# Three attention maxima moved on VectorE, and TensorE products with zero at its waits, in a pipelined four-stage network

## The chip, the cores and the metric

One core of one Trainium2 chip. The metric is device time in microseconds (us) of one execution of the program; lower is better.

## The reference, cut to what matters

`x` holds 128 graphs ("blocks") of 128 nodes with 128 features. Four stages follow each other, each added to `x` behind a layer norm; `adj` holds the neighbours within a block, `edge_index` 524,288 edges between all 16,384 nodes.

```python
x = x + gnn0(norm(x), adj)            # dense graph attention in each block
x = x + ffn0(norm(x), edge_index)     # sparse attention over the edges scores 4 experts, top 2 mixed
x = x + gnn1(norm(x), adj)            # transformer layer, 8 heads of 16, masked by adj:
#   s    = where(allowed, (q * scale) @ k.T, -inf)        per block and head, 128 x 128
#   attn = softmax(s); ctx = attn @ v; then Wo, norm, relu MLP of width 512, norm
x = x + ffn1(norm(x))                 # shared expert + top 2 of 8 experts, width 512
```

The softmax of gnn1 takes each row's maximum over the keys, head by head, before the exponential. The change touches where these maxima are taken in time, and nothing of what they are.

## The kernel before, in words

All engines run programs written by hand, with semaphores between them; each engine works off its own list strictly in its written order. P is 128, Q is 4, a chunk is Q blocks, and there are 32 chunks.

The program has these parts in time. First the sort of the edges and gnn0, to about 1,500 us. Then **the turns**, a software pipeline over the chunks, to about 4,700 us: turn i takes the edges of chunk i (G), the mixing of experts and the attention of chunk i-1 (D), the rest of the attention layer of chunk i-2 (E), its MLP for chunk i-3 (F), and the shared expert and routing of chunk i-4 (H). `each_iteration` writes four turns out, loops over pairs of turns, and writes the last ones out. Then the routed experts, tile by tile, and the final sum.

In a turn the edge work comes in **groups** of 9 columns of 128 edges. There are 256 groups in all. Each of the four blocks of a chunk has a `first_group(q)`, written out, and `other_groups(q)`, a loop over the rest. On TensorE one `group` is: wait for VectorE's one-hot columns, `dstscore` (line 1115, 27 small products into `psG`), wait for VectorE's values ("parts"), `sums_of` (line 1132, 9 products into `p5`). On VectorE a `group` is lines 1752 to 1767: it needs TensorE's `dstscore` of that group, a buffer of the ring that SyncE fills, and rows that ScalarE loads (`load_row_dst`, lines 810 and 811).

The attention of one block q goes: `scores(q)` on TensorE (lines 1165 and 1167, into `pS`); `greatest(q)` on VectorE (line 1785, the row maxima of all 8 heads, step "max"); `exp(q)` on ScalarE (line 853, 8 activations); `probs_T` on TensorE (line 1174, transposes, in halves a and b) with a ScalarE copy behind each (line 695); `context(q)` on TensorE (line 1179) and on VectorE (lines 1790 and 1791). `probs_and_scores(q)` waits for exp(q), turns half a, makes scores(q+1) and turns half b. Since the scores have one buffer, scores(q+1) must wait for exp(q), and exp(q) for max(q).

What stands around the maxima on VectorE in the second half of a turn, in order: first_group(2); max 0; F: add and layer-norm moments (lines 1864 to 1866, 1447, 1451), which wait for ScalarE's "n2"; H: add the shared expert (line 1870), which waits for TensorE's "down" (line 1310); other_groups(2); E: `a1` (line 1875) and its moments; `newton` (lines 1431 to 1439) and the two shifts "norm3" and "norm1" (line 1879); max 1; first_group(3); context 0; max 2; other_groups(3); context 1; max 3. ScalarE has, in the same stretch: exp 0; its groups of block 2; copies of probabilities; F: normalise to `xr` (line 826, needs "norm3") and store it (line 930); exp 1; first_group(3); copies; E: normalise `a1` (needs "norm1"); exp 2; other_groups(3); copies; exp 3.

`p5` is a 2 KB bank of 512 fp32 columns. `sums` is its first 240. Nothing reads columns 256 to 511 in the turns.

Of the kernel before, what the change touches and what calls it, by code (L numbers as in the profile page):

```python
# [15 lines left out]
P = 128  # L16
Q = 4
T = Q * P
# [69 lines left out]
def program(nc, a, NB, NE):  # L88
# [35 lines left out]
    with ExitStack() as ctx:  # L124
# [61 lines left out]
        onesb = sb("onesb", [P, P], BF16)  # L186
        zerob = sb("zerob", [P, 64], BF16)
# [130 lines left out]
        p5 = psum("p5", [P, T])  # L318
# [369 lines left out]
        def _(act):  # L688
# [3 lines left out]
            def copy(steps, i, name, dst, src, *waits):  # L692
                for st, what in waits:
                    act.wait_ge(st.sem, st.at(i, what))
                act.activation(dst, src, ACT.Copy).then_inc(steps.sem, 1)  # L695
# [133 lines left out]
            def iteration(i, G, D, E, F, H):  # L829
# [15 lines left out]
                def other_groups(q):  # L845
                    if G:
                        with act.Fori(bounds[q] + 1, bounds[q + 1]) as g:
                            group(g)

                def exp(q):  # L850
                    act.wait_ge(VD.sem, VD.at(d, f"max{q}"))
                    for k in range(H1):
                        m = act.activation(pexp[:, k, :], pS[:, k, :], ACT.Exp, bias=nmax[:, q, k:k + 1])  # L853
                    m.then_inc(AD.sem, 1)

                def probs_T(steps, c, half, by, bank):
                    k = 4 * "ab".index(half[-1])
                    copy(steps, c, half, PTs[:, k:k + 4, :], bank.rearrange("p (h i) -> p h i", h=4), (by, half))
# [63 lines left out]
                if D:  # L922
                    probs_T(AD, d, "PT0a", TD, pT)
                    probs_T(AD, d, "PT0b", TD, pT)
                if F:
                    act.wait_ge(VF.sem, VF.at(f_, "norm3"))
                    act.wait_ge(xrow_out, 16 + 16 * f_)
                    normalised(AF, f_, "xr", xr, lambda q: X[:, bass.ds(f_ * Q + q, 1), :].rearrange("p o f -> p (o f)"), 2)
                    act.wait_ge(AF.sem, AF.at(f_, "xr"))
                    act.dma_start(by_block[:, bass.ds(f_ * Q + DUMMIES, Q), 0:P], xr.rearrange("p (q f) -> p q f", q=Q)).then_inc(xrow_out, 16)  # L930
                if D:
                    exp(1)
                first_group(3)
                if D:
                    probs_T(AD, d, "PT1a", TD, pT)
# [3 lines left out]
                    normalised(AE2, e, "n1", a1, lambda q: a1[:, q * P:(q + 1) * P], 3)  # L939
                if F:  # L940
                    copy(AF, f_, "xT3", xTb[:, :], pB0[:, :], (TF, "xT3"))
                if D:
                    exp(2)
                other_groups(3)
                if D:
                    probs_T(AD, d, "PT2a", TD, pT)
                    probs_T(AD, d, "PT2b", TD, pT)
                    exp(3)
# [26 lines left out]
        def _(pe):  # L975
# [49 lines left out]
            for i in range(NCH + 2):  # L1025
# [42 lines left out]
                if A:  # L1068
# [3 lines left out]
                    for q in qs:  # L1072
                        pe.matmul(p4[:, q * P:(q + 1) * P], bufA[:, q * P:(q + 1) * P], w["g_a2"], start=False, stop=False,
                                  skip_group_check=True)
# [47 lines left out]
            pe.wait_ge(d_split, 1)  # L1122
            dstscore(0, block_of(0)).then_inc(TG.sem, TG.n)

            def iteration(i, G, D, E, F, H):
                d, e, f_, h = i - 1, i - 2, i - 3, i - 4
                bounds = [first_of(pe, i, 0)] if G else []
# [9 lines left out]
                def group(g, q, first=False):  # L1137
                    block = block_of(g + 1)
                    pe.wait_ge(VG.sem, VG.at(g - 1, "OT_after_next"))
                    dstscore(g + 1, block).then_inc(TG.sem, 2 if first else 1)  # L1140
                    if not first:
                        pe.wait_ge(VG.sem, VG.at(g - 1, "parts"))
                        sums_of(g - 1, q).then_inc(TG.sem, 1)

# [9 lines left out]
                def other_groups(q):  # L1154
                    if G:
                        if q == 0 and D:
                            pe.wait_ge(VD.sem, VD.at(d, "agg"))
                        pe.matmul(sums[:, q * 3 * VW:(q + 1) * 3 * VW], onesb[:, :], zerob[:, 0:3 * VW], start=True, stop=False, skip_group_check=True)
                        with pe.Fori(bounds[q] + 1, bounds[q + 1]) as g:
                            group(g, q)  # L1160

                def scores(q):
                    for k in range(2):
# [20 lines left out]
                              skip_group_check=True)  # L1184

                def probs_and_scores(q):
                    pe.wait_ge(AD.sem, AD.at(d, f"exp{q}"))
                    probs_T(TD, f"PT{q}a", pT)
                    scores(q + 1)
                    pe.wait_ge(AD.sem, AD.at(d, f"PT{q}a"))  # L1190
                    probs_T(TD, f"PT{q}b", pT)
# [142 lines left out]
                if F:  # L1334
                    pe.wait_ge(AF.sem, AF.at(f_, "xT3"))
                    for q in qs:
                        m = pe.matmul(pB0[:, q * E1:(q + 1) * E1], xTb[:, q * P:(q + 1) * P], w["m_Wr"][:, :], start=True, stop=True)
                    m.then_inc(TF.sem, 1)

            each_iteration(pe, iteration)  # L1340

# [27 lines left out]
        def _(vec):  # L1369
# [74 lines left out]
            def moments(chain, src, to):  # L1444
                vec.sem_inc(passed, 1)
                for q in qs:
                    chain.count(vec.bn_stats(bst[:, q, :], src(q)))
                chain.wait(vec)
                vec.sem_inc(passed, 1)
                for q in qs:  # L1450
                    chain.count(vec.bn_aggr(to[:, q, :], bst[:, q, :]))
                chain.wait(vec)
# [282 lines left out]
            def iteration(i, G, D, E, F, H):  # L1735
# [38 lines left out]
                def other_groups(q):  # L1774
                    if G:
                        vec.sem_inc(passed, 1)
                        with vec.Fori(bounds[q] + 1, bounds[q + 1]) as g:
                            group(g)
# [4 lines left out]
                def greatest(q):  # L1783
                    vec.wait_ge(TD.sem, TD.at(d, f"sc{q}"))
                    sig(VD, d, f"max{q}", vec.tensor_reduce(nmax[:, q, :], pS[:, :, :], AX, ALU.max, negate=True))  # L1785

                def context(steps, chain, c, q, by):
                    cx = ctxp.rearrange("p (h f) -> p h f", h=H1)
                    vec.wait_ge(by.sem, by.at(c, f"ctx{q}"))
                    do(chain, vec.reciprocal(cden[:, :], cx[:, :, HD]))  # L1790
                    sig(steps, c, f"ctx{q}", vec.tensor_tensor(ctxs[:, q * P:(q + 1) * P].rearrange("p (h f) -> p h f", h=H1), cx[:, :, 0:HD],  # L1791
                                                              cden[:, :].unsqueeze(2).broadcast_to([P, H1, HD]), ALU.mult))
# [63 lines left out]
                if H:  # L1856
                    slots(h)
                first_group(2)
                if D:
                    greatest(0)  # L1860
                if F:
                    vec.wait_ge(AF.sem, AF.at(f_, "n2"))
                    a2q = a2.rearrange("p (q f) -> p q f", q=Q)
                    do(cF, vec.tensor_tensor(a2q, a2q, w["a_g2"][:, :].unsqueeze(1).broadcast_to([P, Q, P]), ALU.mult))
                    do(cF, vec.tensor_tensor(at_chunk(f_), at_chunk(f_), a2q, ALU.add))
                    do(cF, vec.tensor_tensor(at_chunk(f_), at_chunk(f_), w["a_b2"][:, :].unsqueeze(1).broadcast_to([P, Q, P]), ALU.add))
                    moments(cF, lambda q: at_block(f_, q), mv_two[:, 0:Q, :])
                if H:
                    vec.wait_ge(TH.sem, TH.at(h, "down"))
                    sig(VH, h, "shared", vec.tensor_tensor(at_chunk(h), cols(pB0), at_chunk(h), ALU.add))  # L1870
                other_groups(2)
                if E:
                    vec.wait_ge(TE2.sem, TE2.at(e, "attn"))
                    vec.wait_ge(AE2.sem, AE2.at(e, "res"))
                    sig(VE, e, "a1", vec.tensor_tensor(a1[:, :], pB1[:, :], res[:, :], ALU.add))
                    moments(cE, lambda q: a1[:, q * P:(q + 1) * P], mv_two[:, Q:2 * Q, :])
                if E or F:
                    newton(cN, mv_two[:, :, 1], nb_two[:, 0, :], nb_two[:, 1, :], nb_two[:, 2, :], nbi_two[:, :], rs_two[:, :])
                    shift = lambda k: vec.scalar_tensor_tensor(nbias[2 + k], mv_two[:, k * Q:(k + 1) * Q, 0], -1.0, rs[2 + k], ALU.mult, ALU.mult)
                    if F:  # L1880
                        sig(VF, f_, "norm3", shift(0))
                    if E:
                        sig(VE, e, "norm1", shift(1))
                if D:
                    greatest(1)
                first_group(3)
                if D:
                    context(VD, cD, d, 0, TD)
                    greatest(2)
                other_groups(3)  # L1890
                if D:
                    context(VD, cD, d, 1, TD)
                if E:
                    vec.wait_ge(AE2.sem, AE2.at(e, "n1"))
# [119 lines left out]
```

## Time and profile before

| | us |
|---|---|
| median of 3 runs (5562.02 to 5573.74) | 5562.12 |
| profiled execution, its own time | 5563.39 |
| its span, first to last instruction | 5561.7 |

| engine | busy us | share of the span |
|---|---|---|
| TensorE, matmuls (PE) | 4239.6 | 76% |
| VectorE (DVE) | 3556.5 | 64% |
| ScalarE (ACT) | 2184.4 | 39% |
| GpSimd (POOL) | 2699.4 | 49% |

Busy is the union of an engine's instructions in time. PE is matmuls and PEld weight loads, which run beside them. The granted clock is TensorE's, as a share of full speed: 1.00 is 2.4 GHz and 0.50 is 1.2 GHz, its two levels; a mean between them tells how long each was granted. "Issue" is time in which an engine waited for nothing that the profile shows. A line number is that of the kernel before.

### The profile page before, as it was taken

To read this page: it belongs to the slowest core of one execution; us is meant where nothing else is said; L and a number is where in the kernel's file an instruction comes from. 1 tells how busy PE (TensorE), PEld (TensorE's weight loads), DVE (VectorE), ACT (ScalarE), POOL (GpSimd) and SP (SyncE) were. 2 spreads that over 40 slices of the span, in tenths; PEclk is the share of its full clock that TensorE was granted. 3 is DMA by queue.
4 is the path that set the end of the run, shared out by engine and by line. 5 is a ranking of instruction groups with operands and counts; after the bars stand their busy time and mean duration, and the time that the engine had idled before them with its cause. 6 is when DMAs were issued, how large, how long until landed. Compare 5 with 4: busy or idle time off the path is not lost.

```text
span 5561.7 us, 110311 instructions
## 1 busy us (share of the span) xinstructions
PE 4239.6 (76%) x26354; PEld 2997.3 (54%) x26418; DVE 3556.5 (64%) x9822; ACT 2184.4 (39%) x4483; POOL 2699.4 (49%) x2719
## 2 busy tenths in 40 slices
PE   1777777777337888888888888888888887159993
PEld 1555555555225566656566565656656565137772
DVE  8898878887546767676766767676676764102223
ACT  1555555554202344334333433434343344024441
POOL 0000000000277777777667566766676637755552
PEclk8888878888656777777777777777777777579997
DMA  3010000010533333333333333333333322244447
GB/s 114 31 36 31 31 35 29 31 36 27 98 59 64 69 65 71 62 70 63 62 64 63 68 61 69 62 67 61 63 68 63 68 53 82 80 123 140 139 140 229
DMA packets 461605, 395.62 MB, mean 71 GB/s; under 512 B 136734, under 2 KB 361838, under 8 KB 460542
## 3 DMA queue, kind: packets, MB, share of 16 engines
q1 hardware_dynamic: 236478, 183.37, 11.3%
q0 software_dynamic: 86656, 68.38, 11.2%
q10 hardware_dynamic: 137920, 137.36, 8.7%
q8 instruction: 244, 4.00, 0.3%
q14 instruction: 307, 2.51, 0.2%
HBM read 259.90 MB, written 96.50 MB: 64 GB/s over the span
## 4 chain that ended last, share of the span: by engine, by line
PE 38%; DVE 29%; issue 15%; POOL 7%; ACT 5%; DVEq 4%; DMA 2%; ACTq 1%; SPq 0%; POOLq 0%
PE p L1363 5%; PE pS L1167 4%; DVE spare L1404 4%; POOL columns L653 4%; PE pS L1009 3%; POOL xslot L668 3%; PE psG L1356 2%; PE pS L1356 2%; PE p L1132 2%; PE p L1021 2%; DVE X L1845 2%; PE psG L1115 2%; PE p L1179 1%; PE p L985 1%; PE p L1174 1%
## 5 line engine op out<-in xcount | busy, mean ns | idle before, releaser
L653 POOL DMA_INDIRECT columns<-node_rows,spare x2048 | 2095.1, 1023 | 771.8 <-issue 767.8
L1404 DVE TENSOR_TENSOR spare<-spare 128x2048 f32<-128x2048 f32 (+1 forms) x442 | 748.9, 1745 | 33.7 <-ACT spare L703 27.1
L617 POOL PARTITION_ALL_REDUCE gmall<-gmx x1 | 2.3, 2312 | 1395.8 <-DVE gmx L1591 1395.8
L1115 PE MATMUL psG<-dm,words 128*128 x6939 | 326.9, 170 | 178.4 <-DVE words L1695 107.0
L1132 PE MATMUL p<-spare,Og 128*128 x2304 | 378.4, 212 | 63.7 <-DVE spare L1767 34.4
L1115 PEld LDWEIGHTS psG<-dm,words 128*128 (+1 forms) x6939 | 290.1, 100 | 246.1 <-issue 221.5
L679 POOL DMA_INDIRECT yrows<-big,small x288 | 282.8, 982 | 270.5 <-DVE sm L1948 198.2
L695 ACT ACTIVATE spare<-p 128x512 f32<-128x512 f32 x256 | 153.0, 598 | 663.3 <-PE p L1174 629.5
L1179 PE MATMUL p<-vext,spare 128*128 128x17 f32 x2048 | 348.2, 317 | 75.3 <-DVE bufC L1791 42.3
L1179 PEld LDWEIGHTS p<-vext,spare 128*128 128x128 f32 x2048 | 341.7, 260 | 106.0 <-issue 105.4
L1690 DVE SCALAR_TENSOR_TENSOR Og<-ring_dst,pair_base,iota_rel 128x1152 bf16 x256 | 363.6, 1420 | 14.0 <-issue 14.0
L1132 PEld LDWEIGHTS p<-spare,Og 128*128 x2304 | 228.5, 99 | 206.1 <-issue 80.1
L668 POOL DMA_INDIRECT xslot<-spare x256 | 253.6, 990 | 160.5 <-issue 80.7
L853 ACT ACTIVATE big<-pS,nmax 128x128 f32<-128x128 f32 x1024 | 278.2, 383 | 129.1 <-DVE nmax L1785 108.6
L1785 DVE TENSOR_REDUCE nmax<-pS 128x8 f32<-128x1024 f32 x128 | 156.8, 1225 | 250.8 <-PE pS L1167 247.2
L1752 DVE TENSOR_TENSOR pairw<-ring,psG 128x72 f32 x256 | 59.7, 233 | 388.4 <-SPq L527 130.0
L1954 DVE TENSOR_TENSOR big<-p,small 128x512 f32<-128x512 f32 x72 | 49.8, 692 | 401.3 <-PE p L1363 401.3
L1009 PE MATMUL pS<-xTb,big 128*128 128x512 f32 x512 | 276.5, 668 | 0.0
L1363 PE MATMUL p<-spare,hid 128*128 128x128 f32 x2304 | 269.0, 275 | 0.0
L1021 PE MATMUL p<-big,hid 128*128 128x128 f32 x2048 | 263.1, 282 | 0.0
L1363 PEld LDWEIGHTS p<-spare,hid 128*128 128x128 f32 x2304 | 262.9, 192 | 0.0
L1021 PEld LDWEIGHTS p<-big,hid 128*128 128x128 f32 x2048 | 238.7, 192 | 29.2 <-issue 29.2
(441 smaller groups left out, 8742.4 us busy)
## 6 DMA issues: line engine op xcount, KB each, us to landing
spare<-dst_line ACTq DMA_DIRECT2D x259, 288.0 KB
spare<-in_m_W SPq DMA_DIRECT2D x148, 256.0 KB, 2.9
expert_rows<-yb SPq DMA_DIRECT2D x32, 1024.0 KB, 4.3
columns<-node_rows,spare POOLq DMA_INDIRECT x2048
yb<-expert_rows ACTq DMA_DIRECT2D x32, 1024.0 KB
ring<-columns SPq DMA_DIRECT2D x256, 126.0 KB
columns<-xslot SPq DMA_DIRECT2D x74, 264.0 KB, 3.3
spare<-yrows SPq DMA_DIRECT2D x32, 512.0 KB, 8.8
```

Source lines behind the costliest of these rows:

```text
L653: pool.indirect_dma_start(out=columns[:, k, :], out_offset=None, in_=node_rows, in_offset=bass.IndirectOffsetOnAxis(ap=gidx[:, k:k + 1], a ...
L668: pool.indirect_dma_start(out=xslot, out_offset=bass.IndirectOffsetOnAxis(ap=row[:, ROW + o:ROW + o + 1].bitcast(U32), axis=0), in_=row[:, ...
L679: pool.indirect_dma_start(out=yrows, out_offset=bass.IndirectOffsetOnAxis(ap=dest[h][:, q:q + 1], axis=0), in_=yst[h][:, q, :], in_offset= ...
L853: m = act.activation(pexp[:, k, :], pS[:, k, :], ACT.Exp, bias=nmax[:, q, k:k + 1])
L1009: pe.matmul(pS[:, 4 * f:4 * f + 4, :], w["f_W1"][:, e, f, :], xTb[:, :], start=True, stop=True).then_inc(TE.sem, 1)
L1021: m = pe.matmul(p7[:, q * P:(q + 1) * P], hid[:, f, q * P:(q + 1) * P], w["f_W2"][:, e, f, :], start=False, stop=(f == 1), skip_group_chec ...
L1115: m = pe.matmul(d8[:, bass.ds(g % 2, 1), k * 8:(k + 1) * 8].rearrange("p o f -> p (o f)"), OT[:, bass.ds(g % 2, 1), k * P:(k + 1) * P].rea ...
L1132: m = pe.matmul(sums[:, q * 3 * VW:(q + 1) * 3 * VW], og(g)[:, k, :], values[:, :, :, k, :].rearrange("p o s f -> p (o s) f"), start=False ...
L1179: m = pe.matmul(ctxp[:, head * (HD + 1):(head + 1) * (HD + 1)], PTs[:, head, :], vext[:, q, head, :], start=True, stop=True)
L1363: m = pe.matmul(out[:, q * P:(q + 1) * P], hid1[:, f, q * P:(q + 1) * P], tile_W2[h][:, f, :], start=(f == 0 and q == 0), stop=(f == FC - ...
L1404: m = vec.tensor_tensor(y[o], x[0], x[1], op)
L1690: return vec.scalar_tensor_tensor(Og[:, bass.ds(g % OGS, 1), :, :].rearrange("p o k e -> p (o k) e"), dst, pair_base[:, bass.ds(g >> 1, 1) ...
```

## The change: what it does

On VectorE max 0 goes behind F's moments, max 1 ahead of `newton` and the shifts, and max 2 behind other_groups(3). On ScalarE exp 1 goes ahead of F's normalise and its store, and exp 2 behind other_groups(3). On TensorE a new function issues products of a bf16 matrix of ones with 256 columns of zeros, accumulated into the unread half of `p5`: one between the two halves of each group, three behind each group of the loops, three ahead of each wait for exp 0, 1 and 2, and six at a turn's end.

```diff
@@ ScalarE, iteration @@
                     probs_T(AD, d, "PT0b", TD, pT)
+                    exp(1)
                 if F:
...
                     act.dma_start(by_block[:, bass.ds(f_ * Q + DUMMIES, Q), 0:P], xr.rearrange("p (q f) -> p q f", q=Q)).then_inc(xrow_out, 16)
-                if D:
-                    exp(1)
                 first_group(3)
...
+                other_groups(3)
                 if D:
                     exp(2)
-                other_groups(3)
-                if D:
                     probs_T(AD, d, "PT2a", TD, pT)
@@ TensorE @@
+            def idle_products(n):
+
+                for _ in range(n):
+                    pe.matmul(p5[:, T // 2:T], onesb[:, :], zerob[:, :].unsqueeze(1).broadcast_to([P, 4, 64]), start=False, stop=False, skip_group_check=True)
+
...
                     if not first:
+                        idle_products(1)
                         pe.wait_ge(VG.sem, VG.at(g - 1, "parts"))
                         sums_of(g - 1, q).then_inc(TG.sem, 1)
...
                         with pe.Fori(bounds[q] + 1, bounds[q + 1]) as g:
                             group(g, q)
+                            idle_products(3)
...
                 def probs_and_scores(q):
+                    if G:
+                        idle_products(3)
                     pe.wait_ge(AD.sem, AD.at(d, f"exp{q}"))
...
                     m.then_inc(TF.sem, 1)
+                if G:
+                    idle_products(6)
@@ VectorE, iteration @@
                 first_group(2)
-                if D:
-                    greatest(0)
                 if F:
...
                     moments(cF, lambda q: at_block(f_, q), mv_two[:, 0:Q, :])
+                if D:
+                    greatest(0)
                 if H:
...
                     moments(cE, lambda q: a1[:, q * P:(q + 1) * P], mv_two[:, Q:2 * Q, :])
+                if D:
+                    greatest(1)
                 if E or F:
                     newton(...)
...
-                if D:
-                    greatest(1)
                 first_group(3)
                 if D:
                     context(VD, cD, d, 0, TD)
-                    greatest(2)
                 other_groups(3)
                 if D:
+                    greatest(2)
                     context(VD, cD, d, 1, TD)
```

## Rows read from the trace of the kernel before

**Rows 1.** Stretches of the turns, and the last stage: us, busy by engine, clock, DMA.
```profile
core 0: us, PE busy (x) PEld busy (x) DVE busy (x) ACT busy (x) POOL busy (x), PEclk, DMA share, GB/s
2650.00:3650.00 1000.00, 860.63 (x5751) 600.83 (x5760) 702.24 (x2374) 397.52 (x865) 669.08 (x670) 0.74 0.35 64
4950.00:5450.00 500.00, 500.00 (x2960) 368.53 (x2960) 102.74 (x469) 217.16 (x336) 264.04 (x270) 1.00 0.48 140
```

**Rows 2.** Two source lines of VectorE: count, ns minimum/median/maximum, first and last start.
```profile
L1797 DVE TENSOR_REDUCE ones_zero<-p x32: 399/401/408, 1615.9 to 4588.2; 128x80 f32<-128x240 f32 x32
...
L1690 DVE SCALAR_TENSOR_TENSOR Og<-ring_dst,pair_base,iota_rel x256: 1404/1419/1477, 1521.0 to 4577.9; 128x1152 bf16 x128
```

**Rows 3.** The chain that ended last, by engine over the whole span.
```profile
PE 38%; DVE 29%; issue 15%; POOL 7%; ACT 5%; DVEq 4%; DMA 2%; ACTq 1%; SPq 0%; POOLq 0%
```

**Rows 4.** Stretches of 3 us within one turn, columns as in the first group.
```profile
3012.00:3015.00 3.00, 2.67 (x13) 2.56 (x13) 1.84 (x5) 2.31 (x9) 2.39 (x3) 0.50 0.42 98
3018.00:3021.00 3.00, 3.00 (x6) 1.09 (x5) 0.00 (x0) 0.00 (x0) 2.39 (x3) 0.52 0.79 118
3021.00:3024.00 3.00, 2.89 (x45) 2.32 (x43) 1.65 (x3) 2.43 (x6) 2.15 (x3) 1.00 0.21 13
```

**Rows 5.** TensorE in order of time: start, us, what, [idle before, releaser].
```profile
3011.08 3.59 PE L1179 MATMUL p<-vext,spare 128*128 128x17 f32 x16 [0.77 <-issue]
3015.78 1.12 PE L1174 MATMUL p<-ident,big 128*128 128x128 f32 x4 [1.11 <-ACT big L853]
3016.69 0.63 PE L1165 MATMUL pS<-parts,far_ident 128*128 128x512 bf16 x1
3017.11 1.92 PE L1167 MATMUL pS<-big,xT 128*128 128x512 f32 x2
...
3020.93 0.60 PE L1174 MATMUL p<-ident,big 128*128 128x128 f32 x4
...
3027.90 1.09 PE L1174 MATMUL p<-ident,big 128*128 128x128 f32 x4
...
3035.87 1.79 PE L1115 MATMUL psG<-dm,words 128*128 x27 [2.37 <-issue]
...
3082.55 2.07 PE L1283 MATMUL pS<-a_Wqkv,xT 128*128 128x128 f32 x8 [0.20 <-issue]
...
3086.80 0.82 PE L1115 MATMUL psG<-dm,words 128*128 x27
...
3104.38 0.38 PE L1165 MATMUL pS<-parts,far_ident 128*128 128x512 bf16 x1
3104.59 1.02 PE L1167 MATMUL pS<-big,xT 128*128 128x512 f32 x2
...
3106.52 0.60 PE L1174 MATMUL p<-ident,big 128*128 128x128 f32 x4
```

**Rows 6.** VectorE and ScalarE in order of time, the same turn.
```profile
3008.35 0.23 DVE L1431 TENSOR_SCALAR nb_two<-mv_two 128x8 f32<-128x8 f32 x1
3011.32 1.22 DVE L1785 TENSOR_REDUCE nmax<-pS 128x8 f32<-128x1024 f32 x1
3021.14 1.23 DVE L1785 TENSOR_REDUCE nmax<-pS 128x8 f32<-128x1024 f32 x1 [3.21 <-PE pS L1167]
3096.30 1.23 DVE L1785 TENSOR_REDUCE nmax<-pS 128x8 f32<-128x1024 f32 x1 [2.26 <-PE pS L1167]
3101.60 0.69 DVE L1870 TENSOR_TENSOR X<-p,X 128x512 f32 x1 [0.23 <-DVE mv_two L1451]
...
3024.08 2.16 ACT L853 ACTIVATE big<-pS,nmax 128x128 f32<-128x128 f32 x8
```

**Rows 7.** Whom TensorE waited for, 2400 to 4400 us: total us, times, longest.
```profile
PE p L1174 <- ACT big L853: 38.0, 21, 2.6
PE psG L1115 <- issue: 32.6, 26, 3.4
PE p L1132 <- DVE spare L1767: 17.8, 20, 1.1
```

## The prediction

> **What bounds the kernel now.** I read the stretches of time first. In the turns TensorE is busy 860.63 of 1000 us, at a granted clock of 0.74; in the last stage it is busy all the time, at 1.00 [rows 1]. VectorE is busy 702.24 of 1000. A mean of 0.74 over levels 0.50 and 1.00 is full speed 48% of the time. Then the length of a turn: 32 sums from 1615.9 to 4588.2 us are 31 steps of 95.9 us, and 256 one-hot rows over 32 turns are 8 groups a turn [rows 2]. The turns hold 32 x 95.9 = 3,069 of the 5,562 us; the sort ahead of them and the experts behind them are not touched.
>
> The chain that ended last is TensorE for 38% and VectorE for 29%, with 15% of issue [rows 3]. So neither engine is the bound: they hand over to each other. In order of time [rows 5, 6] the hand-overs are scores, maximum, exponential, transposes, the next scores. The longest wait for ScalarE is there: the transposes of block 1 start at 3015.78, behind 1.11 us of idle, because exp 1 stands behind F's normalise, and max 1 (3011.32) behind `newton` (begun 3008.35). Over 2000 us TensorE waited 38.0 us for exponentials, that is 1.8 us a turn (2000 / 95.9 = 20.9 turns), and 17.8 us for parts, 0.9 a turn [rows 7].
>
> Last the clock [rows 4]: at 3018 to 3021 TensorE is busy 3.00 of 3.00 us at 0.52, at 3021 to 3024 at 1.00. In front of the slow stretch stands the context, 16 products of 17 columns in 3.59 us, and the wait; wide products follow at half speed until the clock comes back. A set of scores with its start to the next transposes takes 4.24 us there (3016.69 to 3020.93) and 2.14 us at full clock (3104.38 to 3106.52) [rows 5].
>
> **The change part by part, for one full turn.**
>
> *Number and price of the products.* One in each of 8 groups, three behind each of the 4 groups of the loops, three ahead of exp 0, 1 and 2, six at the end: 8 + 12 + 9 + 6 = 35. The trace has no product of 256 columns. The bf16 one of 512 columns lets the next begin 0.42 us later at half clock (3016.69 to 3017.11) and 0.21 us later at full (3104.38 to 3104.59) [rows 5]; half the columns, an estimate from these, are 0.21 and 0.105 us, at a clock of 0.74 about 0.16 us. So 35 x 0.16 = 5.6 us a turn; below nothing if a wait takes them all, above 35 x 0.21 = 7.4 us.
>
> *What hides them.* The six at the turn's end (0.96 us) lie in the idle 2.37 us ahead of the next group [rows 5]: nothing. The eight inside groups cost 1.3 us; 0.9 us a turn is waited there anyway, but not in every group, so 0.5 us is hidden. The three behind block 0's group (0.48 us) lie where VectorE runs its long mixing chain: nothing. The other 3.6 us lie on TensorE's own work: behind the groups of blocks 1, 2 and 3, and ahead of exp 0 and 2, whose exponentials were in time (exp 2 ends at 3026.24, its transposes start at 3027.90 [rows 5, 6]). Those ahead of exp 1 would have been hidden in the 1.11 us, but the move below takes that wait away. Cost: 3.6 us x 32 = 115 us.
>
> *Max 1 and exp 1 earlier.* Max 1 comes where `newton` began, 3008.35 for 3011.32, if its scores are there: the transposes behind them are at 3106.52 in the next turn, against 3108 for VectorE, so just. Exp 1 no longer waits for F's normalise. It ends near 3012.2, before TensorE ends its context (3014.67). The wait goes: up to 1.8 us a turn [rows 7], 58 us. F's and E's shifts come one maximum (1.22 us) later; TensorE turns `xr` only behind the transposes at 3020.93 [rows 5], some 5 us after it is ready. No cost.
>
> *Max 0 later.* It fills 2.26 us of VectorE idle with F's work [rows 6], and starts some 1.4 us later; exp 0 is then ready near 3101.3, before its transposes at 3103.9. The shared expert's add (3101.60) now waits for TensorE's product instead, which ends about 0.5 us before that. Gain 0.5 us x 32 = 16 us; bound from both sides 0 to 2.26 us a turn.
>
> *Max 2 and exp 2 later.* VectorE's 3.21 us wait at 3021.14 [rows 6] is filled with a group, 4.8 us with its lead. Max 2 then ends near 3024.1 for 3022.4, exp 2 near 3026.7, ahead of 3027.90. ScalarE's group goes ahead of exp 2: one row load more in its queue, none on the path. The group's buffer comes free earlier, but VectorE waited little for the ring in these turns. I take 0; if TensorE runs its context at full clock and comes 1.6 us earlier, the exponential is late by up to 0.4 us (13 us in all).
>
> *The clock.* This decides. Work on the path at half clock in this turn: three of four sets of scores (2.1 us more each), V, K and Q (3082.55 to 3086.80 is 4.25 us, 2.1 at full, an estimate), and four rounds of transposes (0.4 us more each, from the starts in [rows 5]): 3 x 2.1 + 2.1 + 1.6 = 10.0 us. Bounds of the gain: nothing, and 10.0 x 32 = 320 us. The products put wide work where thin work stood: inside the groups, ahead of and behind the context. They cannot make the context wide, so the fall behind it stays in most turns; what they can do is end it sooner or carry full clock over a group. I take a third, 3.4 us a turn, as two stretches of about 3 us like those of [rows 4] done at full instead of half: 110 us. The granted clock of the turns would then be 0.77 to 0.78.
>
> Here a rule speaks against the change. The slow row of [rows 4] has no idle at all, so idle alone does not explain the clock. The Trainium skill, TensorE: Matmul & The Clock Gate, "Why this matters for your kernels", tells to avoid idle gaps of TensorE between bursts of products, and puts the fall of the clock down to them; by that rule the short waits here never were its cause, the term of 110 us is nothing, and the sum is 115 - 74 = 41 us slower.
>
> *Sum*: +115 - 58 - 16 - 110 = -69 us. The span 5561.7 becomes 5493, the profiled execution's own time 5563.4 becomes 5494; the median of the three runs lies 1.3 us below that execution, so I say 5494.
>
> **The rivals.**
>
> *A. The products are pure cost* (slower). Place: the five places on TensorE's own work. Price 115 us against 74 from the moves: 5563 + 41 = 5604. It decides once the clock gives back less than 41 us, 1.3 us a turn. For it: the fall behind the context stays, and at half clock each product costs 0.21. Against it: full clock comes back after wide work, which products are.
>
> *B. They cancel*: a clock gain of 1.3 us a turn, 5562. For it: both terms are near each other in size and follow the same products.
>
> *C. The clock stays up.* Two thirds of the 10.0 us come back, 6.7 x 32 = 214 us: 5563 + 41 - 214 = 5390. For it: a stretch that stays at full brings the next work nearer, and full clock came back behind dense work. Against it: 62% of the chain is not TensorE [rows 3], and VectorE's mixing chain of over 25 us a turn gets no shorter.
>
> *D. The moves do nothing*, as the products fill the very wait they open: 58 of the 74 us fall away, 5552 with my clock term. For it: exp 1's transposes come behind 7 more products since TensorE's last wait. It is inside the range.
>
> **How the numbers follow.** Forecast (with D) 0.44, own range 5440 to 5552; A 0.26; B 0.12; C 0.18. Faster by over 0.2% (11 us, about what a measurement of this kernel can tell from no change) is the forecast and C: 0.62; within 0.2% B: 0.12; slower A: 0.26. The upper end takes in A, 5605. The lower takes in C: 5390. What lies outside, a clock gain of over two thirds, or none with all products at 0.21 us, I give 2 in 10.
>
> **What would show it.** Right: clock of the turns 0.77 or more; turns of about 93.7 us; no wait of line 1174 for exponentials; the 2.26 and 3.21 us ahead of the maxima on VectorE gone; product rows of 0.1 to 0.2 us; sums and scores no later within the turn. Wrong: clock still 0.74 with products between busy rows (A); waits of line 1174 under exp 2 or exp 0 (a moved maximum is late); VectorE's adds at line 1870 waiting for TensorE by more than before. My largest doubt is the third taken for the clock, which no row of before can give.

## The result, and the profile after

The changed kernel is slower: median 5616.55 us (three runs, 5616.51 to 5625.12) against 5562.12. The ratio is 1.0096, 95% interval 1.0072 to 1.012. The forecast was 5494 us; 5616.55 lies above its range (5390 to 5605) and on the side of rival A. The profiled execution took 5625.12 us, its span is 5623.5.

A stretch of the turns, to be held against [rows 1] (same columns):

```profile
2650.00:3650.00 1000.00, 886.81 (x6018) 621.27 (x6027) 682.22 (x2294) 394.25 (x861) 671.78 (x663) 0.76 0.34 63
```

The clock rose, 0.76 for 0.74, and TensorE is busier, 887 for 861 us. VectorE does less in the same time: the turns are slower. The first and last starts of VectorE's sum say by how much. The second row below is the added products, 1,110 of them; both are source lines as in [rows 2]:

```profile
L1806 DVE TENSOR_REDUCE ones_zero<-p x32: 397/400/408, 1616.7 to 4649.5; 128x80 f32<-128x240 f32 x32
...
L1126 PE MATMUL p<-zerob,onesb x1110: 269/273/421, 1522.9 to 4648.3; 128*128 128x256 bf16 x185
```

A turn is (4649.5 - 1616.7) / 31 = 97.8 us for 95.9; 31 steps of 1.95 us more are 60 us, all but 2 us of what the two profiled spans differ by (5623.5 and 5561.7). Whom TensorE waited for, 2400 to 4400 us, as in [rows 7]:

```profile
PE psG L1113 <- issue: 46.4, 31, 4.2
PE p L1179 <- ACT spare L695: 24.8, 18, 1.6
...
PE p L1179 <- ACT big L853: 1.2, 1, 1.2
```

(Line 1179 is the transposes, 1174 before; 1113 is `dstscore`.) The wait for exponentials is gone, 38.0 us to 1.2, as forecast. A new one stands in its place: the second half of the transposes waits 24.8 us for ScalarE's copy of the first half, line 695. The kernel before has no such wait in that stretch. ScalarE in order of time shows why. First the kernel before, then the changed one, in the same part of a turn:

```profile
3011.21 1.65 ACT L826 ACTIVATE spare<-X,nbias_two,rs_two 128x128 f32 x4 [2.45 <-DVE nbias_two L1879]
3013.02 0.41 ACTq L930 DMA_DIRECT2D xrows<-spare  x1
3013.55 2.18 ACT L853 ACTIVATE big<-pS,nmax 128x128 f32<-128x128 f32 x8 [0.69 <-ACT spare L826]
3015.33 0.35 ACTq L811 DMA_DIRECT2D spare<-dst_line  x1
3016.93 0.60 ACT L695 ACTIVATE spare<-p 128x512 f32<-128x512 f32 x1 [1.21 <-PE p L1174]
```

```profile
3145.11 2.18 ACT L853 ACTIVATE big<-pS,nmax 128x128 f32<-128x128 f32 x8 [2.18 <-DVE nmax L1794]
3148.19 1.65 ACT L826 ACTIVATE spare<-X,nbias_two,rs_two 128x128 f32 x4 [0.89 <-DVE nbias_two L1890]
3150.00 0.42 ACTq L931 DMA_DIRECT2D xrows<-spare  x1
3152.31 0.35 ACTq L811 DMA_DIRECT2D spare<-dst_line  x1
3153.39 0.60 ACT L695 ACTIVATE spare<-p 128x512 f32<-128x512 f32 x1 [3.55 <-DVE spare L1776]
```

Before, the copy ran as soon as its transposes were done. Now the exponential comes first, but the copy stands behind F's normalise (which waits for "norm3", itself one maximum later on VectorE), its store, and first_group(3)'s row load, 2.31 us behind the store in both kernels. The profile puts the copy's idle time down to VectorE, whose semaphore the row load needs; but the trace has that semaphore there at once, and ScalarE's queue at work between the store and the copy, with register instructions and two table reads (0.59 and 0.29 us) around the load. TensorE in order of time, the same stretch of the changed kernel:

```profile
3148.36 1.06 PE L1179 MATMUL p<-ident,big 128*128 128x128 f32 x4
...
3154.04 0.66 PE L1179 MATMUL p<-ident,big 128*128 128x128 f32 x4 [1.43 <-ACT spare L695]
```

The transposes that it copies started at 3148.36; the copy ran 5.0 us later. VectorE waits more than before in two places, for the rows that ScalarE loads (8.3 us in the same stretch of the kernel before) and, in its add, for TensorE (no such wait before):

```profile
DVE words L1704 <- DMA spare<-dst_line: 41.8, 34, 2.2
...
DVE X L1879 <- PE p L1317: 40.6, 20, 3.3
```

The wait for rows is not the work of max 1 and exp 1: it is 2.5 us where they alone are moved, and 21.1 where max 2 and exp 2 alone are (both runs stand below).

Where in a turn the time goes: starts on TensorE behind the turn's VectorE sum, each a mean over 23 turns (the seventh to the 29th), worked out from the instructions in order of time; the last column is the mean step from sum to sum, over 31.

| us behind the sum | scores 0 | scores 1 | scores 2 | scores 3 | router | turn |
|---|---|---|---|---|---|---|
| before | 49.18 | 60.74 | 74.17 | 84.68 | 88.09 | 95.88 |
| changed | 48.69 | 61.00 | 71.13 | 85.66 | 89.87 | 97.83 |
| products_only | 49.36 | 61.96 | 75.23 | 84.87 | 88.41 | 96.24 |
| one_only | 49.17 | 61.09 | 71.45 | 85.73 | 89.95 | 97.78 |
| one_xr | 49.31 | 60.78 | 72.30 | 83.42 | 87.00 | 94.95 |
| one_xr_products | 48.91 | 61.23 | 71.20 | 82.15 | 85.31 | 93.48 |

The changed kernel has scores 2 forward by 3.04 us, and loses 4.02 us between scores 2 and scores 3 (14.53 us for 10.51) and 0.80 from there to the router.

What TensorE does in the two stretches between the starts of scores 1, 2 and 3, over the same 23 turns. "Context 0" is the context of block 0, which stands in the first stretch, and "context 1" that of block 1, in the second; in brackets, how many of the 23 took over 3 us.

| | idle us, 1 to 2 | of it for exp 1 | clock, 1 to 2 | context 0, us | idle us, 2 to 3 | clock, 2 to 3 | context 1, us |
|---|---|---|---|---|---|---|---|
| before | 2.76 | 1.81 | 0.65 | 3.59 (23) | 0.32 | 0.77 | 2.67 (10) |
| changed | 0.92 | 0 | 0.88 | 2.25 (3) | 1.71 | 0.74 | 3.32 (21) |
| products_only | 4.18 | 3.25 | 0.81 | 1.96 (0) | 0.05 | 0.85 | 1.95 (0) |
| one_only | 1.00 | 0 | 0.80 | 2.98 (12) | 1.57 | 0.65 | 3.55 (23) |
| one_xr | 0.92 | 0 | 0.68 | 3.59 (23) | 0.38 | 0.75 | 2.73 (9) |
| one_xr_products | 0.93 | 0 | 0.90 | 2.10 (2) | 0.12 | 0.81 | 2.26 (0) |
| products_narrow | 2.87 | 1.93 | 0.67 | 3.59 (23) | 0.27 | 0.84 | 2.03 (1) |
| one_xr_narrow | 1.00 | 0 | 0.73 | 3.48 (21) | 0.30 | 0.68 | 3.27 (18) |

### The profile page after: what moved, and what is told of

Its sections match the earlier page's. It is cut to its first block, busy times and chain, and to the rows that moved or that the text cites. A ratio compares the mean times of both kernels' runs of the same rounds, so it can differ in the third digit from the quotient of the medians.

```text
span 5623.5 us, 112503 instructions
## 1 busy us (share of the span) xinstructions
PE 4368.6 (78%) x27464; PEld 3088.7 (55%) x27528; DVE 3552.2 (63%) x9822; ACT 2187.9 (39%) x4483; POOL 2721.5 (48%) x2719
## 4 chain that ended last, share of the span: by engine, by line
PE 36%; DVE 29%; issue 15%; POOL 8%; ACT 5%; DVEq 4%; DMA 2%; ACTq 1%; SPq 0%; POOLq 0%
POOL columns L653 5%; PE p L1372 5%; DVE spare L1413 4%; PE pS L1172 3%; PE pS L1007 3%; POOL xslot L668 3%; PE psG L1365 2%; PE pS L1365 2%; PE p L1019 2%; DVE X L1854 2%; PE p L1317 2%; PE p L1135 2%; PE psG L1113 1%; PE p L1184 1%; DVE nmax L1794 1%
## 5 line engine op out<-in xcount | busy, mean ns | idle before, releaser
L1113 PE MATMUL psG<-dm,words 128*128 x6939 | 356.5, 170 | 195.4 <-DVE words L1704 96.9
L1113 PEld LDWEIGHTS psG<-dm,words 128*128 (+1 forms) x6939 | 310.4, 100 | 276.9 <-issue 243.3
```

Source lines behind the costliest of these rows:

```text
L1113: m = pe.matmul(d8[:, bass.ds(g % 2, 1), k * 8:(k + 1) * 8].rearrange("p o f -> p (o f)"), OT[:, bass.ds(g % 2, 1), k * P:(k + 1) * P].rea ...
```

## The experiments

Each was timed in five rounds against the kernel before on the same chip; the ratio is to its runs there, in brackets the 95% interval.

**Theories.** P: the products are the cost and the moves gain (rival A). Q: the move of exp 1 puts the copy and the row load behind F's work on ScalarE, and that is the cost. The changed kernel was taken apart first.

**products_only**: the TensorE part of the change alone.

> The kernel before with the products alone. Theory P (the products are the cost, the moves gain): some 115 us of product time on TensorE's own work less what the clock gives back, so 1.0 to 2% slower than before, 5620 to 5670 us. Theory Q (the moves put ScalarE's copy of block 1's transposes behind the normalise, its store and a row load, and that is the cost): the products are near neutral, within 0.5% of before, with their share ahead of exp 1 hidden in the old wait of 1.1 us; granted clock of the turns about 0.76.

Measured: 5567.36 us, 0.9998 (0.9990 to 1.0007). P falls. The stretch 2400 to 4400 us (columns as in [rows 1]), first of the kernel before, then of this one:

```profile
2400.00:4400.00 2000.00, 1725.98 (x11572) 1207.63 (x11592) 1392.74 (x4678) 802.42 (x1765) 1370.62 (x1371) 0.74 0.35 64
```

```profile
2400.00:4400.00 2000.00, 1763.18 (x12295) 1225.22 (x12292) 1392.33 (x4675) 799.25 (x1755) 1369.24 (x1364) 0.76 0.35 64
```

VectorE's busy time, the measure of progress, is the same; TensorE's rose by 37 us and the clock by 0.02. 1,110 products are neutral in sum. They are not without effect: context 0 takes 1.96 us for 3.59, but exp 1 comes no earlier, and TensorE's wait for it grows by 1.44 us a turn, which takes most of that back. Over 2400 to 4400 us the wait for exponentials is 68.1 us for 38.0. The rows are the waits of this run, then a context and the transposes behind it, before and in this run:

```profile
PE p L1181 <- ACT big L853: 68.1, 21, 3.5
```

```profile
3110.82 3.59 PE L1179 MATMUL p<-vext,spare 128*128 128x17 f32 x16 [0.80 <-issue]
3116.98 1.11 PE L1174 MATMUL p<-ident,big 128*128 128x128 f32 x4 [2.57 <-ACT big L853]
```

```profile
3116.94 1.95 PE L1186 MATMUL p<-vext,spare 128*128 128x17 f32 x16 [0.86 <-issue]
...
3122.82 1.12 PE L1181 MATMUL p<-ident,big 128*128 128x128 f32 x4 [3.36 <-ACT big L853]
```

**moves_only**: the VectorE and ScalarE parts alone.

> The kernel before with the three moves alone, no products. Theory P: faster than before by 40 to 75 us (0.7 to 1.3%), 5490 to 5520 us. Theory Q: not faster; scores of block 2 start 3 us earlier in a turn as in the changed kernel, but the transposes behind them wait for ScalarE, and a turn is as long or up to 1 us longer than before: 5560 to 5595 us.

Measured: 5607.49 us, 1.0069 (1.0057 to 1.0081), a little above Q's bound and on its side: the moves carry most of the loss.

**one_only**: max 1 and exp 1 alone.

```diff
@@ ScalarE @@
                     probs_T(AD, d, "PT0b", TD, pT)
+                    exp(1)
                 if F:
...
-                if D:
-                    exp(1)
                 first_group(3)
@@ VectorE @@
                     moments(cE, lambda q: a1[:, q * P:(q + 1) * P], mv_two[:, Q:2 * Q, :])
+                if D:
+                    greatest(1)
...
-                if D:
-                    greatest(1)
                 first_group(3)
```

> Max 1 and exp 1 moved alone. Theory P: the wait of line 1174 for exponentials goes and nothing takes its place: 1.8 us a turn, 5500 to 5515 us. Theory Q: a wait of the second half of the transposes for ScalarE's copy takes its place, 1.0 to 1.5 us a turn; 5545 to 5575 us.

Measured: 5618.88 us, 1.0084 (1.0071 to 1.0098), worse than either theory said. Q's wait for the copy is there, 18.7 us in 2000, but it stands in only 9 of the 21 turns. Between scores 2 and 3 a turn loses 3.8 us; 1.25 us of it are idle time (1.57 for 0.32), and the rest is work at a lower clock, 0.65 for 0.77. The context of block 1 takes over 3 us in all 23 turns, where the kernel before has that in 10. One row at half clock, and one of the kernel before at full:

```profile
PE p L1173 <- ACT spare L695: 18.7, 9, 2.4
...
3155.56 3.60 PE L1178 MATMUL p<-vext,spare 128*128 128x17 f32 x16 [0.21 <-issue]
```

```profile
3124.50 1.95 PE L1179 MATMUL p<-vext,spare 128*128 128x17 f32 x16 [0.27 <-issue]
```

**two_only**: max 2 and exp 2 alone, as in the change.

> Max 2 and exp 2 moved alone. As predicted it costs and gains nothing: within 0.2% of before. Rival: the group ahead of max 2 waits for a row that ScalarE has loaded only lately, and exp 2 comes late for its transposes: 0.5 to 1.5 us a turn, 5578 to 5610 us. With max 1 not moved the row is loaded as early as before, so theory Q, which puts the row's lateness down to the moved normalise, expects the first.

Measured: 5591.1 us, 1.0038 (1.0025 to 1.0051): the rival, by its size and by both its steps. VectorE waits 0.73 us a turn for the row in the group that now stands ahead of max 2 (a mean over the same 23 turns), and not at all there before. TensorE's wait for exponentials (line 1174, here 1173) grew from 38.0 to 58.9 us, 1.0 us a turn; over the 23 turns 0.65 us a turn of it stand ahead of block 2's transposes, where there was none, and the rest ahead of block 1's.

```profile
PE p L1173 <- ACT big L853: 58.9, 33, 3.8
```

**zero_only**: max 0 alone.

> Max 0 moved alone. By what was forecast: 0 to 1% faster, 5546 us likeliest, as VectorE fills its idle with F's work. If the effects of the moves add, all three (1.0069) less max 1 (1.0084) and max 2 (1.0038) leave 0.9947: 5530 us. Rival: exp 0 comes late for its transposes, or nothing is gained since VectorE then waits for the shared expert's product: 5560 to 5580 us.

Measured: 5573.82 us, 1.0003 (0.9994 to 1.0012): nothing, as the rival said. The three moves each alone sum to 47 + 21 + 2 = 70 us, where moves_only costs 38 (0.69% of 5562): they overlap. The whole change costs 53, which its three runs don't tell from moves_only (1.0072 to 1.012 against 1.0057 to 1.0081).

**one_xr**: one_only with ScalarE's list in another order. F's normalise and store go behind the copy of the first half. The rival here is theory K: the clock behind the early scores 2 is the greater part of the cost, whatever ScalarE's order.

```diff
@@ ScalarE, one_only to one_xr @@
                     exp(1)
+                first_group(3)
+                if D:
+                    probs_T(AD, d, "PT1a", TD, pT)
                 if F:
                     act.wait_ge(VF.sem, VF.at(f_, "norm3"))
...
-                first_group(3)
                 if D:
-                    probs_T(AD, d, "PT1a", TD, pT)
                     probs_T(AD, d, "PT1b", TD, pT)
```

> Max 1 and exp 1 moved, and F's normalise and store on ScalarE moved too: behind first_group(3) and the first copy of block 1's probabilities, ahead of the second. Theory Q (ScalarE's queue): the copy is in time again and the row load earlier, so the 47 us of one_only go and more: 5500 to 5550 us, no wait of the transposes for the copy. Theory K (the clock: scores 2, started right behind the context, run at half speed in full and leave the next context and scores 3 at half speed too, and this is the greater part of the cost): still slower than before, 5575 to 5610 us, granted clock of the turns 0.73 as in one_only.

Measured: 5534.57 us, 0.9936 (0.9923 to 0.9950). The same move of max 1 and exp 1 is 0.84% slower with F's work ahead of the copy and 0.64% faster with it behind, so the place of that block decides the sign, and K as put falls. The low clock between scores 2 and 3 went with it (0.75 for 0.65), and so it was a consequence of the order too; how one leads to the other, and what each costs by itself, no run isolates. Nor does one move F's work alone on the kernel before, so how much of the 0.64% needs max 1 to be earlier is open. The order on ScalarE, in time:

```profile
3105.12 0.60 ACT L695 ACTIVATE spare<-p 128x512 f32<-128x512 f32 x1 [2.50 <-PE p L1174]
3105.62 1.64 ACT L826 ACTIVATE spare<-X,nbias_two,rs_two 128x128 f32 x4
3107.43 0.41 ACTq L934 DMA_DIRECT2D xrows<-spare  x1
3110.01 0.60 ACT L695 ACTIVATE spare<-p 128x512 f32<-128x512 f32 x1 [2.76 <-PE p L1174]
```

The Trainium skill, TensorE: Matmul & The Clock Gate, "Architectural detail: the array is 16× 32×32, not 1× 128×128", calls ScalarE's queue strictly first in, first out. The trace agrees: in the changed kernel the copy did not overtake a normalise, a store and a load that it did not need.

**moves_xr** and **after_xr**: the same order on ScalarE with all three moves, without and with the products.

> All three moves with the same mend on ScalarE, no products. Theory Q: 5490 to 5550 us. Theory K: 5560 to 5600 us, clock 0.74 or less.

> The changed kernel with the same mend on ScalarE. Theory Q: 40 to 90 us faster than the changed kernel, 5520 to 5575 us. Theory K: within 0.4% of the changed kernel, 5595 to 5620 us, with the wait for the copy gone and the clock as it was, 0.76.

Measured: 5557.07 us, 0.9969 (0.9958 to 0.9981), which lies 7 us above Q's range, and 5553.53 us, 0.9964 (0.9951 to 0.9978), as Q said. The changed kernel with that one block of ScalarE's list moved behind one copy and one row load is 1.3% faster than as it is, and faster than the kernel before. What still waits in it is block 2's exponential:

```profile
PE p L1180 <- ACT big L853: 31.4, 21, 2.5
```

**two_vector**: max 2 behind other_groups(3) on VectorE, ScalarE as before.

> Max 2 moved behind other_groups(3) on VectorE alone; exp 2 stays ahead of the groups on ScalarE. Theory V (max 2 itself is late for exp 2 and its transposes): as two_only or slower, since ScalarE's row load now waits behind the later exp 2: 5590 to 5615 us. Theory S (ScalarE's group ahead of exp 2 is what makes exp 2 late): within 0.15% of before.

Measured: 5589.57 us, 1.0046 (1.0032 to 1.0059), at V's lower end. Max 2 itself is late, starting at 80.3 us behind the sum for 77.7 (means as in the table); two_only has it at 80.3 as well.

**one_xr_products**: one_xr with the products, neither max 0 nor max 2 moved.

> Max 1 and exp 1 moved with ScalarE's mend, and the products, but neither max 0 nor max 2. Theory add (effects add): 0.9936 times 0.9998, 5530 to 5545 us. Theory gap (the products are neutral only because some fill the old wait for exp 1, which is gone here): 0.3 to 0.6% slower than one_xr, 5550 to 5570 us. Theory clock (no wait left, so the products keep full speed up for longer): under 5515 us.

Measured: 5491.51 us, 0.9863 (0.9848 to 0.9878), below all that was expected but "clock", whose 5515 it beats: the fastest of all versions, 1.4% faster than the kernel before. Here the products gain 0.7%, where alone they gained nothing. The second table shows a reason: context 0 is again shorter, 2.10 us for 3.59, and now no wait for exp 1 takes that back. With all three moves, where block 2's exponential is waited for, the products again gain nothing that can be told (0.9969 and 0.9964).

**after_xr_without_two**: one_xr_products with max 0 moved too.

> The changed kernel with ScalarE's mend and without the move of max 2 and exp 2; that is one_xr_products with max 0 moved too. Theory two (max 2 behind its group is the whole 1.0% between after_xr and one_xr_products): as one_xr_products, 5485 to 5505 us. Theory zero (max 0 moved costs here, since TensorE at a higher clock comes sooner for exp 0): 5515 to 5545 us.

Measured: 5497.61 us, 0.9873 (0.9857 to 0.9888). Max 0 is neutral again, and the move of max 2 and exp 2 is the 0.9% between this and after_xr.

**products_narrow, products_double** on the kernel before, **one_xr_narrow, one_xr_double** on one_xr: 8 columns for 256 in each product, or twice as many products.

```diff
-                    pe.matmul(p5[:, T // 2:T], onesb[:, :], zerob[:, :].unsqueeze(1).broadcast_to([P, 4, 64]), start=False, stop=False, skip_group_check=True)
+                    pe.matmul(p5[:, T // 2:T // 2 + 8], onesb[:, :], zerob[:, 0:8], start=False, stop=False, skip_group_check=True)
```

> The products before with 8 columns in place of 256, in the same number and places, no moves. Theory two terms (their time and what the clock gives back cancel): a product of 8 columns costs about 0.03 to 0.07 us, some 1.5 us a turn of which half is hidden, and the clock stays at 0.74: 5570 to 5595 us, 0.1 to 0.5% slower than before and slower than the wide products. Theory hidden (the wide products lie in waits, and cost and give nothing): within 0.1% of before, as the wide ones.

> Twice as many products of 256 columns in every place, no moves. Theory two terms: 5.6 us more a turn, of which little is hidden by now, against a clock that rises again, to about 0.78 in the turns: 0.5 to 2% slower, 5600 to 5680 us. Theory hidden: the waits are full, so all that is added shows, 2 to 3% slower. If the clock were the greater term: at or below 5560 us, and clock 0.80 or more.

> As one_xr_products, but the products have 8 columns in place of 256. Theory clock (the 0.7% that the wide products gain here come from full speed granted longer): the gain goes, 5525 to 5545 us, within 0.2% of one_xr, clock near 0.767 against 0.789. Theory instructions (what helps is something else than their columns, as the narrow ones gained 0.35% on the kernel before): 5480 to 5515 us.

> As one_xr_products with twice as many products. If the clock still pays for them: 0.1 to 0.6% faster than one_xr_products, under 5490 us. If the first set took what was to be had: 0.2 to 1% slower, 5500 to 5545 us.

| | none | narrow | wide | wide, double |
|---|---|---|---|---|
| on the kernel before, ratio | 1 | 0.9965 (0.9952 to 0.9979) | 0.9998 (0.9990 to 1.0007) | 0.9992 (0.9983 to 1.0001) |
| clock, 2400 to 4400 us | 0.74 | 0.74 | 0.76 | 0.79 |
| on one_xr, ratio | 0.9936 (0.9923 to 0.9950) | 1.0004 (0.9995 to 1.0013) | 0.9863 (0.9848 to 0.9878) | 0.9974 (0.9963 to 0.9984) |
| clock, 2400 to 4400 us | 0.74 | 0.73 | 0.79 | 0.80 |

On one_xr the wide products beat the narrow ones by 1.4%, at a clock of 0.79 for 0.73. The two differ in their columns alone, and more columns by themselves take more time, so the higher clock is the likely source of the gain. Doubling them there takes the clock from 0.79 to 0.80 and costs 1.1%. On the kernel before all four versions lie within 0.35% of each other.

All four runs fell outside what was expected. The narrow products were expected to cost 0.1 to 0.5% on the kernel before, or nothing, and gained 0.35% (5551.58 us). The double ones were expected to cost 0.5% or more, or to gain at a clock of 0.80, and did neither (5565.93). The narrow ones on one_xr were expected at 5525 to 5545 us or below, and took 5571.26: their 0.7% over one_xr is a cost that no theory had. The double ones on one_xr took 5552.06, 7 us above the range of "the first set took what was to be had". What the narrow ones do shows between scores 2 and 3: on the kernel before context 1 is slow in 1 turn of 23 for 10 (clock there 0.84 for 0.77), on one_xr in 18 for 9 (0.68 for 0.75). Why they shift the clock one way here and the other way there is not settled.

## Why the prediction was wrong, point by point

- *Number, price and cover of the products, and the clock term* (+115 and -110 us): their sum, +5 us, fits what products_only measured, -1 (0.9998, give or take 5), but that is in part luck. Neither term was measured by itself. The prediction held that the products "cannot make the context wide" and that the fall behind it stays; in products_only context 0 was at half clock in none of the 23 turns, and the wait for exp 1, which the prediction did not let grow, took 1.44 us a turn back. The forecast clock of 0.77 to 0.78 was 0.76. Rival A, products as pure cost, gave nearly the measured time (5604) by the wrong cause.
- *Max 1 and exp 1 earlier* (-58 us): **the step that failed.** It measured +47 (1.0084). "F's and E's shifts come one maximum later ... No cost" looked only at who needs `xr`, and not at what stands behind F's normalise on ScalarE: the copy of block 1's first half. It waits for work that now comes later than exp 1 and the transposes, and between scores 2 and 3 a turn gained 1.25 us of idle time and fell to a clock of 0.65 for 0.77. With the copy and first_group(3)'s row load ahead of F's work the step measures -36 (0.9936). Even then it is less than 58. (The row load itself cost nothing here: VectorE waited 2.5 us in 2000 for rows in one_only.)
- *Max 0 later* (-16 us): measured +2, within its bounds at nothing. VectorE's add only waits for TensorE instead, 40.6 us in 2000 in the changed kernel, or 2.0 a turn; the 0.5 us before it were not on the path.
- *Max 2 and exp 2 later* (0): measured +21 (1.0038), and 0.9% with the products and the new order on ScalarE. Two things were mis-sized. Max 2 came 2.6 us later (80.3 for 77.7), where 1.7 was forecast (3024.1 for 3022.4), with 0.73 us of wait for a row that "none on the path" had left out. And the cover between exp 2's end and its transposes was read in a turn where the context took 3.59 us; in 13 of 23 turns of the kernel before it ran faster than that, and TensorE was there earlier. That was named and priced at 13 us in all; the wait ahead of block 2's transposes in two_only, 0.65 us a turn, is 21.
- *Rival D* was closest in kind, a gain lost again in TensorE's list, but it named the products as what takes the old wait's place, and not another wait.
- *The rule held against the change.* The Trainium skill, TensorE: Matmul & The Clock Gate, "Why this matters for your kernels", warns against idle gaps of TensorE between bursts of products, since they bring the clock down. By that rule the prediction had a case in which the products give nothing back. The runs don't bear that case out: TensorE's longest idle time between 2400 and 4400 us is 4.2 us in products_only for 3.4 before, and its longest wait for an exponential 3.5 for 2.6, and yet wide products took the clock from 0.74 to 0.76, and to 0.79 when doubled.

## What to carry to other kernels

When a step is moved forward in an in-order queue, list every instruction that it jumps over, and then every one that stood behind both: those now wait for what was jumped. Price the step only when the next consumer of the queue is in time too; here one block of code moved behind one copy and one row load turned +0.84% into -0.64%. Work that speeds up one engine gains only where that engine does not then wait for another: the filler products on TensorE gained 0.7% once the waits for exponentials were gone, and nothing that could be told with one of them left.

## What was not expected of the hardware

The granted clock rises with filler at no net cost, even doubled (0.74 to 0.79 at a ratio of 0.9992). And a step that starts earlier can cost twice: in one_only scores 2 started 2.7 us earlier, but the clock behind them was 0.65 for 0.77, and the next context took 3.55 us for 2.67 (means of 23 turns).
